# Eight-core recurrent layer with a gated feed-forward: second set of decay slots, y rounded by ScalarE, weight splits issued in pairs, and another home for the fourth tile of x

**Profiler page.** How to read it: one execution, slowest core, us unless ns; L and a number is a source line. 1 busy time by engine, 2 the same in 40 slices (tenths; PEclk the granted TensorE clock), 3 DMA queues, 4 the chain that set the end, 5 groups by cost and what they waited for, 6 DMA issues and landing times.

```text
span 2385.9 us, 31880 instructions; the slowest of 8 cores (2368.8 to 2385.9 us)
## 1 busy us (share of the span) xinstructions
PE 2255.4 (95%) x9744; PEld 1846.4 (77%) x9744; DVE 1205.3 (51%) x1666; ACT 812.9 (34%) x1046; POOL 1713.7 (72%) x904
## 2 busy tenths in 40 slices
PE   4899999999999999997868999999999999999978
PEld 3678888888888888776646888888888888887857
DVE  4675453454444444435547654444444444443545
ACT  5542222223222222475245422232222222225650
POOL 5348977988988898554464588889879878984541
PEclk9899999999999999999979999999999999999989
DMA  5543222322322222624863432232232222225336
GB/s 171 143 143 98 94 97 71 106 71 89 106 71 89 98 79 73 201 87 135 249 205 120 146 111 71 94 101 71 89 107 80 81 92 84 96 98 170 133 102 215
DMA packets 94774, 270.61 MB, mean 113 GB/s; under 512 B 10512, under 2 KB 10640, under 8 KB 94608
## 3 DMA queue, kind: packets, MB, share of 16 engines
q1 hardware_dynamic: 80784, 243.40, 31.5%
q10 hardware_dynamic: 13824, 25.17, 3.0%
HBM read 234.98 MB, written 33.55 MB: 113 GB/s over the span
## 4 chain that ended last, share of the span: by engine, by line
PE 70%; DVE 7%; DMA 6%; issue 5%; POOL 5%; ACT 4%; SPq 1%; ACTq 0%; DVEq 0%; POOLq 0%
PE pg L658 20%; PE pg L660 20%; PE pg L724 14%; PE pg L727 14%; DMA wk<-ggD 2%; DMA wp<-wall 1%; POOL bc L1114 1%; POOL bx L1114 1%; DMA wc<-wall 1%; DVE wc L1400 1%; ACT bc L800 1%; DVE pg L1313 1%; DVE pg L1409 1%; DVE pg L1280 1%; DVE pg L1279 1%
## 5 line engine op out<-in xcount | busy, mean ns | idle before, releaser
L658 PE MATMUL pg<-q,bs 128*128 128x512 f32 x2272 | 892.6, 393 | 31.3 <-ACT sm L979 13.6
L660 PE MATMUL pg<-q,bs 128*128 128x512 f32 x2272 | 890.5, 392 | 0.0
L658 PEld LDWEIGHTS pg<-q,bs 128*128 128x128 f32 x2272 | 430.7, 190 | 128.7 <-issue 38.7
L1114 POOL TENSOR_TENSOR bs<-wp,bs 128x1024 fp32r<-128x1024 f32 x156 | 376.9, 2423 | 196.1 <-ACT bs L800 196.0
L660 PEld LDWEIGHTS pg<-q,bs 128*128 128x128 f32 x2272 | 430.8, 190 | 89.8
L1114 POOL TENSOR_TENSOR bc<-wc,bc 128x1024 fp32r<-128x1024 f32 x128 | 307.5, 2402 | 56.1 <-ACT bc L800 56.1
L1341 DVE SCALAR_TENSOR_TENSOR msk<-pg,selbd,sm 128x512 uint8<-128x512 f32 x192 | 144.2, 751 | 402.5 <-PE pg L660 402.1
L800 ACT ACTIVATE bs<-wp 128x1024 fp32r<-128x1024 f32 x156 | 165.2, 1059 | 533.9 <-POOL wp L1102 436.9
L800 ACT ACTIVATE bc<-wc 128x1024 fp32r<-128x1024 f32 x128 | 135.6, 1060 | 594.4 <-POOL wc L1127 516.7
L1102 POOL TENSOR_TENSOR wp<-wp 128x1024 f32<-128x1024 f32 x112 | 266.5, 2403 | 11.1 <-DMA wp<-wall 11.1
L1114 POOL TENSOR_TENSOR bx<-wc,bx 128x1024 fp32r<-128x1024 f32 (+1 forms) x128 | 233.4, 1846 | 0.0
(11 more groups left out here) (160 smaller groups left out, 3342.4 us busy)
## 6 DMA issues: line engine op xcount, KB each, us to landing
wp<-wall SPq DMA_DIRECT2D x200, 512.0 KB, 4.3
wc<-wall SPq DMA_DIRECT2D x128, 512.0 KB, 4.3
wk<-wall SPq DMA_DIRECT2D x24, 512.0 KB, 5.0
ggD<-wp ACTq DMA_DIRECT2D x32, 256.0 KB, 3.3
pcD<-sm SPq DMA_DIRECT2D x16, 512.0 KB, 3.7
gD<-sm ACTq DMA_DIRECT2D x32, 256.0 KB, 2.7
wk<-pcD SPq DMA_DIRECT2D x32, 256.0 KB, 7.1
wk<-ggD SPq DMA_DIRECT2D x32, 256.0 KB, 6.2
```

The source lines that it names most:

```text
L658: tensor.matmul(bank[:, :], w1[:, k * P:(k + 1) * P], x1, start=(k == 0), stop=False)
L660: return tensor.matmul(bank[:, :], w2[:, k * P:(k + 1) * P], x2, start=False, stop=(k == KC - 1))
L1114: gpsimd.tensor_tensor(two, src, f32(one), OP.subtract).then_inc(p_b2, 1)
```

**Old kernel.**

| what | value |
|---|---|
| median of 3 runs | 2385.65 us |
| profiled execution: its time | 2387.48 us |
| its span (slowest core, of 2368.8 to 2385.9 us) | 2385.9 us |
| PE busy | 2255.4 us (95%) |
| GpSimd busy | 1713.7 us (72%) |
| VectorE busy | 1205.3 us (51%) |
| ScalarE busy | 812.9 us (34%) |
| L1413 on VectorE (first part of y), 32 times | 692 ns median of one |
| PE busy and granted clock, 1180 to 1260 us | 59.55 of 80 us, 0.85 |
| PE busy and granted clock, 2260 to 2320 us | 42.54 of 60 us, 0.84 |

**Task.**

```python
xn = layernorm(x)                                   # x: (8, 2048, 1024) float32
gate, xa = split(xn @ w_in.T)                       # 2 x 1024 columns
xc = causal_conv4(xa) + b_conv
f, i = split(xc @ w_gates.T + b_gates)              # 2 x 1024 columns
alpha = exp(-8 * softplus(forget_base) * sigmoid(f))
u = sqrt(1 - alpha**2 + 1e-6) * sigmoid(i) * xc
h = scan(h[t] = alpha[t] * h[t-1] + u[t])           # along time
s = (gelu(gate) * h) @ w_out.T
logits = xn @ sel_w.T + sel_b                       # 1024 outputs x 8 choices
comp = xn @ comp_w.T + comp_b                       # 8 candidates per output
g = silu(comp of the choice with the largest logit)
out = x + s * g
```

**Change tried.** Four things change. (1) The decays of even and odd channel pairs get two sets of slots (`SF`), alpha is written over the sigmoid that it comes from, the scan writes over u, and `Z` is free as soon as u is formed; the multiplication that forms u moves into `gated`, ahead of both scans of its k. (2) The first part of y is formed by ScalarE (`round_y1`) and the second part by VectorE one step later (`round_y2`), with y in two banks of PSUM in turn. (3) The fourth tile of x lands in `xl`, which shares its space with the second parts of y for tile 1; its loads wait for the last output matmul of the first half, and stand behind one more weight load; the matmul with the means stands one item later. (4) The splits ahead of a half are issued two per step in the first four steps, and some loads change their place in the queue.

```diff
         qt1 = sb("qt1", [P, 16 * TT], F32R)
+        with nc.sbuf_tensor("xl", [P, 16 * TT], F32) as xl:
+            pass
         qt2 = sb("qt2", [P, 16 * TT], F32R)
...
+        def XL(t, k):
+            return cols(xl, 8 + k) if t == 3 else HB(t, k)
...
-        def SF(j):
-            return slot((4, 9, 14, 15)[j])
+        def SF(k, j):
+            return slot(((4, 9, 14, 15), (0, 1, 5, 6))[k // 2 % 2][j])
...
-        def AL(j):
-            return slot((0, 1, 5, 6)[j])
...
 # load_hb
-                if h == 1 and tt == 1:
-                    if k < 2:
-                        sync.wait_ge(a_r, 3)
-                    else:
-                        sync.wait_ge(d_out[5 + (k - 2) // 2], 32)
-                sync.dma_start(out=HB(t, k), in_=tile(xT, k, t)).then_inc(d_hb[8 * tt + k], 16)
+                if t == 3 and k == 0:
+                    sync.wait_ge(mm, GEND[W30[0] + 7])
+                sync.dma_start(out=XL(t, k), in_=tile(xT, k, t)).then_inc(d_hb[8 * tt + k], 16)
...
 # the sync queue
-                    if h == 1 and v < 2:
-                        for q in range(10 + 3 * v, 13 + 3 * v):
+                    if h == 1 and v < 4:
+                        for q in (8 + 2 * v, 9 + 2 * v):
+                            load_g(q)
                             load_x(q)
-                    if h == 1 and v == 4:
+                    if h == 1 and v == 5:
                         for k in range(KC):
                             load_hb(3, k)
...
                     if v in (11, 15, 19):
                         for q in range(v - 7, v - 3):
                             load_xc(r + q)
+                        load_gg(r + v - 9)
+                        load_gg(r + v - 8)
                     if v in (14, 18, 22):
-                        load_gg(r + v - 10)
-                        load_gg(r + v - 9)
-                    if v in (12, 16, 20):
                         load_gg(r + v - 10)
                         load_gg(r + v - 9)
...
 # TensorE
-                    if u == V0[h] + 4:
+                    if u == V0[h] + 5:
                         ln_rows(2 * h + 1)
...
 # ScalarE: evict_gate
                     if kind == "f":
-                        if k >= 2:
-                            scalar.wait_ge(a_e2, r - 3)
+                        if k >= 4:
+                            scalar.wait_ge(v_scan, r - 7)
+                        elif k >= 2:
+                            scalar.wait_ge(d_gs[j], 64 * (h + 1))
...
                         else:
-                            scalar.wait_ge(v_scan, r - 3)
+                            scalar.wait_ge(v_y, r - 3)
+                            if tt == 0:
+                                scalar.wait_ge(v_scan, r - 2)
...
 # ScalarE: decay
                 else:
-                    scalar.wait_ge(v_y, r - 2 if tt == 0 else r - 3)
-                scalar.activation(AL(j), SF(j), AF.Exp,
-                                  scale=ce[:, k:k + 1]).then_inc(a_al, 1)
-                scalar.activation(Z(j), SF(j), AF.Exp,
+                    scalar.wait_ge(v_u, r - 3)
+                scalar.activation(Z(j), SF(k, j), AF.Exp,
                                   scale=ce2[:, k:k + 1]).then_inc(a_e2, 1)
                 scalar.wait_ge(a_e2, r + 1)
+                scalar.activation(SF(k, j), SF(k, j), AF.Exp,
+                                  scale=ce[:, k:k + 1]).then_inc(a_al, 1)
...
+            def round_y1(r):
+                h, q = divmod(r, 16)
+                scalar.wait_ge(v_y, r + 1)
+                if q == 0:
+                    scalar.wait_ge(mm, GEND[W20[h] - 1])
+                scalar.activation(Y1(q % 2, q // 2), pg[6 + r % 2][:, :], AF.Copy,
+                                  scale=1.0 / S).then_inc(a_y1, 1)
...
-                        if v < NR:
-                            split_b1(V0[h] + v + NR)
+                        if v < NR // 2:
+                            split_b1(V0[h] + 2 * v + NR)
+                            split_b1(V0[h] + 2 * v + NR + 1)
...
-                    if NR <= v < 20:
+                    if v in (2, 3):
+                        split_b1(V0[h] + 2 * v + NR)
+                        split_b1(V0[h] + 2 * v + NR + 1)
+                    elif 2 * NR <= v < 20:
                         split_b1(V0[h] + v + NR)
...
 # ScalarE: the gate stage
                     for i in range(2):
                         evict_gate(u + i)
                         split_b1(u + i + NR)
+                        if k > 0:
+                            round_y1(16 * h + 2 * k - 4 + 2 * i)
+                            round_y1(16 * h + 2 * k - 3 + 2 * i)
                     for kk in (k, k + 1):
                         for tt in range(2):
                             decay(h, kk, tt)
                     for i in range(2, 4):
                         evict_gate(u + i)
                         split_b1(u + i + NR)
+                for r in range(16 * h + 12, 16 * h + 16):
+                    round_y1(r)
...
 # VectorE
+            def gated(h, k):
+                for tt in range(2):
+                    r, j = 16 * h + 2 * k + tt, 2 * (k % 2) + tt
+                    if r % 16 == 0:
+                        vector.wait_ge(v_acc, 112 * (h + 1))
+                    vector.wait_ge(a_ig, r + 1)
+                    vector.wait_ge(p_bx, r + 1)
+                    vector.tensor_tensor(SI(j), SI(j), Z(j), OP.mult).then_inc(v_u, 1)
...
 # recur
-                vector.tensor_tensor_scan(Z(j), AL(j), SI(j), first,
+                vector.tensor_tensor_scan(SI(j), SF(k, j), SI(j), first,
                                           OP.mult, OP.add).then_inc(v_scan, 1)
...
+                if r % 16 > 0:
+                    round_y2(r - 1)
                 vector.wait_ge(d_gg[r % 2], 16 * (r // 2 + 1))
-                if r > 0:
-                    vector.wait_ge(v_y2, r)
-                vector.tensor_tensor(y, Z(j), GG(r), OP.mult).then_inc(v_y, 1)
...
-                vector.tensor_scalar(y1, y, 1.0 / S, None, OP.mult).then_inc(v_y1, 1)
-                vector.wait_ge(v_y1, r + 1)
-                vector.scalar_tensor_tensor(y2, f32(y1), -(S - 1.0), y, OP.mult,
+                if r > 1:
+                    vector.wait_ge(v_y2, r - 1)
+                vector.tensor_tensor(pg[6 + r % 2][:, :], SI(j), GG(r), OP.mult).then_inc(v_y, 1)
+
+            def round_y2(r):
+                k, tt = divmod(r % 16, 2)
+                vector.wait_ge(a_y1, r + 1)
+                vector.scalar_tensor_tensor(Y2(tt, k), f32(Y1(tt, k)), -(S - 1.0),
+                                            pg[6 + r % 2][:, :], OP.mult,
                                             OP.add).then_inc(v_y2, 1)
```

More of the change, by code:

```diff
@@ L384, in build @@
         v_u, v_scan, v_hc = sem("v_u"), sem("v_scan"), sem("v_hc")
-        v_y, v_y1, v_y2 = sem("v_y"), sem("v_y1"), sem("v_y2")
+        v_y, v_y2, a_y1 = sem("v_y"), sem("v_y2"), sem("a_y1")
         v_o1, v_o2 = sem("v_o1"), sem("v_o2")
@@ L485, in load_hb @@
                     if k == 0:
-                        sync.wait_ge(v_scan, 16)
-                if h == 1 and tt == 1:
-                    if k < 2:
-                        sync.wait_ge(a_r, 3)
-                    else:
-                        sync.wait_ge(d_out[5 + (k - 2) // 2], 32)
-                sync.dma_start(out=HB(t, k), in_=tile(xT, k, t)).then_inc(d_hb[8 * tt + k], 16)
+                        sync.wait_ge(v_y, 16)
+                if t == 3 and k == 0:
+                    sync.wait_ge(mm, GEND[W30[0] + 7])
+                sync.dma_start(out=XL(t, k), in_=tile(xT, k, t)).then_inc(d_hb[8 * tt + k], 16)
             def store_pc(h, m):
@@ L551, in load_x @@
                 elif BUF_X[q] < 2:
-                    sync.wait_ge(a_e2, 16 * (h + 1))
+                    sync.wait_ge(v_scan, 16 * h + 12)
                 elif BUF_X[q] < 6:
@@ L555, in load_x @@
                 elif BUF_X[q] < 10:
+                    sync.wait_ge(v_u, 16 * (h + 1))
+                elif BUF_X[q] < 14:
+                    sync.wait_ge(v_scan, 16 * (h + 1))
+                else:
                     sync.wait_ge(v_y, 16 * (h + 1))
-                else:
-                    sync.wait_ge(v_scan, 16 * (h + 1))
                 sync.dma_start(out=OX(q), in_=tile(xT, p // 2, 2 * h + p % 2),
@@ L633, in _ @@
                                 load_hb(2, k)
-                        for q in range(6, 10):
+                        for q in range(6, 8 + 8 * h):
                             load_g(r + q)
                             load_x(r + q)
[L637 to L641, removed]
             for m in range(8):
@@ L817, in ln_sq @@
                             scalar.wait_ge(v_y2, 16)
-                        scalar.activation(S2P, HB(t, k), AF.Square).then_inc(a_sq, 1)
+                        scalar.activation(S2P, XL(t, k), AF.Square).then_inc(a_sq, 1)
                         continue
@@ L824, in ln_sq @@
                         if t == 2:
-                            scalar.wait_ge(a_e2, 16)
```

(52 more changed lines are left out.)

**Effect.** About level: a run takes 0.5% more time than it did.

The changed kernel takes 2398.24 us (median of 5 runs), against 2385.65 us before; the ratio of their times is 1.005, with a 95% interval of 1.003 to 1.007. It is slower by half a per cent. (Medians can include runs that the chip disturbed, which the ratios leave out.)

The account below looks back on a forecast made before the run. In the gate stages a loop longer than TensorE's own work, closed by the gelu(gate) load, was taken to hold TensorE. 2385.65 + 19 (gate stages) - 12 (change-over) = 2393 us; predicted 2392, range 2362 to 2412.

Parts of the forecast that it names:

- The gate stage gets longer: Gate stages: rounds about 3 us longer, 5 in the first; some 11 us a half, less 1.5 at its end, 19 in all.
- The loop closes through the load of gelu(gate): Gate stages: sigmoid of i, weight split, piece's load, gelu(gate) load, then y close TensorE's holding loop, 35.1 us a round.
- VectorE's part: Gate stage, first y of a round to end of fourth: three roundings of 0.7 us and one multiplication less, about 12 us.
- All four decays, a table load and one rounding follow the last y: Gate stage, ScalarE: all four y rounded before any decay, so 14 us follow the last y where 5.6 did.
- The change-over gives 12 us back: Change-over: loads start earlier, so of TensorE's 14.8 us wait for the sums of the fourth x, 12 us are credited.
- The end of each half gives 1.5 us back: End of each half: 1.5 us are taken off the some 11 us that the half grows.
- The sum: Whole kernel: 2385.65 + 19 for the gate stages - 12 for the change-over = 2393 us; 2392 us predicted.
- The strongest way to the other side: ScalarE's roundings come without waiting, 32.2 us vanish with the 12, time near 2345 us; faster by over 0.3%: chance 0.33.

**Why the prediction was right, and where its sizes were off.**

The forecast was slower, about 2392 us against 2385.65 before; 2398.24 were measured. Point by point:

**The gate stage gets longer, by 11 us a half, and 1.5 us come back at the end of each: 19 us in all.** Right in mechanism and close in size. In the gate stages TensorE (PE) waits until ScalarE has emptied PSUM by the sigmoids of i, and ScalarE does that only behind its decays. The main cause of the measured slowdown is the place of the new roundings: all four y of a round must be there and rounded by ScalarE, in its program order, before it may start any of the four decays of the next round. Before, ScalarE did two of the four decays while it waited for y. Each gate stage grew from 122.6 and 122.8 us to 132.4 and 132.6 (medians over the cores), 19.6 us together. With the first rounding given back to VectorE and all else as changed, they fell to 105.2 us each and the kernel took 2344.13 us instead of 2398.24. With the same roundings left on ScalarE but two of the four moved behind the decays, it took 2369.19 us. With the gate stage as changed and all the rest put back, the gate stages stayed at 132.2 and 132.9 us and the kernel took 2412.68 us (8 us of what it lost are the parts put back, the rest in its profiled execution is a lower granted clock ahead of the first gate stage). So the work itself, 16 times 0.6 us a half, is not the cost; the waits that it puts ahead of the decays are. They hide what the rest of the change is worth: with VectorE rounding, and with the new slots that let the decays start ahead of y, the kernel is 1.7% faster than before, 35 of the 42 us in the two gate stages.

**The loop closes through the load of gelu(gate), which the change leaves in its place.** Half right. The loop in question: sigmoid of i, split of a weight piece, the piece's load, behind it in the queue the load of gelu(gate), then y. The chain of waits runs through that load before and after, and the forecast that the rounds of a half grow by 5, 3 and 3 us was worked out from it. From one table load ahead of the sigmoids of i to the next, the three rounds of the second half went from 31.8, 34.7 and 35.1 us to 36.0, 38.5 and 38.7 on the slowest core. But with the loads moved ahead of the piece that holds them, the round fell only to 35.2 us and the kernel gained some 6 us (2398 to about 2392), because ScalarE and VectorE form a loop of nearly the same length without it. A chain shows one path; the next longest one isn't in it.

**VectorE's part, from the first y of a round to the end of the fourth, falls to about 12 us.** It went from 16.9 to 11.9 us (2254.48 to 2266.4). The terms that the forecast names, three roundings and one multiplication, are 2.8 us; the gaps between VectorE's instructions, 1.7 us before, went too. One y was still stretched to 2.72 us, under this split of GpSimd:

```profile
2260.79 2.39 POOL L1133 TENSOR_TENSOR bs<-wp,bs 128x1024 fp32r<-128x1024 f32 x1 [8.18 <-ACT bs L798]
```

The Trainium skill, in "SBUF — State Buffer", section "Who interferes with whom", says that a `tensor_tensor` of VectorE with both inputs in SBUF contends with GpSimd's reads, and that the order of issue decides which of the two blocks. The trace agrees: y, whose two inputs lie in SBUF, takes 0.70 us alone and 2.72 us when it is issued 0.22 us after the split began, and it ends 0.55 us after the split does, while the second part of y, with one input in PSUM, takes 0.69 us throughout, also under a split; the scan, whose two long inputs lie in SBUF too, behaves like y (1.28 us alone, 3.42 under two splits in the kernel with the loads of gelu(gate) moved ahead).

**All four decays, a table load and one rounding follow the last y: 14 us.** From the end of the last y (2266.4) to the table load for the sigmoids (2279.61) are 13.2 us. The forecast's own terms, 4 x 2.8 + 1.3 + 0.6, come to 13.1 and not to 14. The Trainium skill, in "ScalarE: Activation LUTs", section "What ACT_TABLE_LOAD costs", gives about 1.28 us for the load itself and 1.38 for a drain on top; the load takes 1.28 us here, but the drain doesn't show, since the next instruction starts 1.30 us after the load's start and the one before ended 0.02 us ahead of it.

**The change-over gives 12 us back.** The right sign, but too much: 8 to 10 us. The stretch between the gate stages fell by 9.6 us (median core), and with the change-over, the early splits and the fourth x put back it rose by 7.9. On the slowest core PE's wait for the sums of the fourth x fell by 12.5 us as credited (14.8 to 2.3), but PE then waited 7.0 us for the normalised fourth x and 4.7 us for PSUM to be emptied by the gelu, waits of 0.4 and 1.8 us before. The term was mis-sized because I took a wait that goes away for time that is gained. The clock takes its part too: on the slowest core PE's idle time between the gate stages fell by 16.5 us, but PE was busy 10.5 us longer at a granted clock of 0.97 instead of 0.98, so that the stretch fell by only 6.0.

**The end of each half gives 1.5 us back.** The stretch behind the second gate stage is 3.3 us shorter in the median core (70.4 to 67.1), but on the slowest core 1.9 us longer.

**The sum.** By the medians of the stretches the change is worth only +2.4 us (19.6 - 9.6 - 4.3 - 3.3), by the slowest core of the two profiled executions +8.7 (2385.9 to 2394.6), by the measured medians +12.6. The 4.3 us are from the stretch ahead of the first gate stage, whose length differs by more than that between kernels of the same order. On the slowest core PE's idle time even fell, from 130.5 to 118.9 us, and its busy time rose by 20.3 us for the same 9744 matmuls, with the core's granted clock at 0.966 instead of 0.980. So in the profiled executions what the slowest core adds to the +2.4 is its granted clock, which I didn't foresee and whose cause is open; no trace shows the other executions. That the forecast of +7 came so near the measured +12.6 is in part luck. The growth of the two gate stages stands on every core, between 15.9 and 22.9 us.

**The strongest way to the other side,** roundings that wait for nothing, the 32.2 us of waits for the sigmoids gone together with the 12, and 2345 us (by these terms 2341): 2344.13 us is what came out once VectorE rounded again, and the order of the roundings is what kept it away. The terms behind that number were others: 35 us in the gate stages, some 7 of them PE's busy time at a granted clock of 1.00 instead of 0.94, and 9 between them.

**What to carry to other kernels.**

An instruction moved to an idle engine brings its waits with it: on an engine that works in program order, put it behind whatever the bottleneck needs from that engine, not where its input is formed. Count the length of the loop (who frees what for whom, once round) before and after, and count the second longest loop too, since taking one member out of the longest gains only the difference. A wait that a profile shows is not the size of what its removal gives. It gave less where another wait stood right behind it (12.5 us of waits gone, 8 to 10 gained at the change-over), and more where the matmul engine's clock rose with it (43 us of idle time gone, 55 gained in the gate stages when VectorE rounded again). So look for the next wait, and look at the granted clock beside it.

**What the hardware showed that I had not expected.**

Ahead of the prediction I had written that TensorE's idle time is the only part that a change of order can give back. That is wrong, since its busy time moves too. In the two gate stages the same matmuls took 218.4 us at a granted clock of 0.91, with 46.0 us of idle time among them, and 207.2 us at 1.00, with 3.2. And the clock can differ where nothing was changed: from 100 to 200 us it was 0.97 to 1.00 on most cores, but 0.81 on four cores of one execution and two of another, and 0.81 to 0.84 on six of a third, which cost each of them 16 us of busy time or more.

VectorE's scan with two inputs in SBUF took 1.28 us when GpSimd was idle and 3.42 us under two splits of GpSimd; y, a product of two tiles in SBUF, took 0.70 and up to 2.72 us. Four such meetings made one chain of VectorE 6.7 us longer than its instructions take alone. And a switch of ScalarE's function table, from the end of the last instruction to the start of the next, took 1.32 us (2279.59 to 2280.91 in the changed kernel), so the two switches of a round are 2.6 us of its 38.75.
